# Cross attention scores: one plain fp32 matmul over 64 rows for two fp32r matmuls of high and low parts

### What does this kernel compute?

```python
def _L0_xattn_ref(x, memories, ln_g, ln_b, Wq, Wkv, Wm, Wo, bo):
    # x (4, 512, 256) after a layer norm, memories (4, 1024, 256), DIM_HEAD = 64
    xn = (x - mu) * jax.lax.rsqrt(var + EPS) * ln_g + ln_b
    q = _split_heads(xn @ Wq)
    kv = xn @ Wkv
    k = _split_heads(kv[..., :INNER])
    v = _split_heads(kv[..., INNER:])
    mem = _split_heads(memories @ Wm)
    k = jnp.concatenate([k, mem], axis=2)
    v = jnp.concatenate([v, mem], axis=2)
    dots = jnp.einsum('bhid,bhjd->bhij', q, k) * scale
    attn = jax.nn.softmax(dots, axis=-1)
    out = jnp.einsum('bhij,bhjd->bhid', attn, v)
    ...
    return out @ Wo + bo
```

### Which lines change?

The tiles `q_dup` and `k_st2` with the high and low parts, and the operations that write them, are gone. `q_f` holds the scaled queries in fp32, and the scores are one plain fp32 matmul for each chunk, over the 64 rows of the unit's head. The scores of units 0 and 1 of the next pair are both computed behind the weighing, ahead of the output projection. The next pair's own values are projected between the last transposes instead of behind the first scores, and VectorE instead of ScalarE copies them out.

```diff
-        q_dup = sb("q_dup", [P, 2, 2, S], F32R, ctx=ctx_b)
-        k_st2 = sb("k_st2", [P, 2, KEYS], F32R, ctx=ctx_b)
+        q_f = sb("q_f", [P, S], ctx=ctx_b)
...
ScalarE
-                def k_high(n):
-                    a.activation(k_st2[0:64, 0, :], ps[0:64, 0:3, :], ACT.Copy).then_inc(b_khi_act, 1)
-
                 def q_out(n):
                     a.wait_ge(b_pq, n + 1 + 1)
-                    for h in range(2):
-                        for half in range(2):
-                            a.activation(q_dup[64 * half:64 * half + 64, h, 0, :], ps[64 * h:64 * h + 64, 3, :],
-                                         ACT.Copy, scale=DB ** -0.5).then_inc(b_hi, 1)
-
-                def vf_out(n):
-                    a.wait_ge(b_pv_ps, n + 1 + 1)
-                    a.activation(v_b[:, 0:4, :], ps[:, 5, :].rearrange("p (a n) -> p a n", a=4), ACT.Copy).then_inc(b_v_f, 1)
+                    a.activation(q_f[:, :], ps[:, 3, :], ACT.Copy, scale=DB ** -0.5).then_inc(b_q, 1)
 
                 def act_pair(i, following):
                     exp(i, 0)
+                    exp(i, 1)
                     v_out(i, 1)
-                    exp(i, 1)
                     v_out(i, 2)
                     exp(i, 2)
...
VectorE
-                def k_out_dve(n):
...
-                def q_out_dve(n):
...
+                def own_v_out(n):
+                    v.wait_ge(b_pv_ps, n + 1 + 1)
+                    v.wait_ge(b_out, n + 1)
+                    v.tensor_copy(v_b[:, 0:4, :], ps[:, 5, :].rearrange("p (a n) -> p a n", a=4)).then_inc(b_v_f, 1)
+
+                def first_units(n):
+                    own_v_out(n)
+                    rowmax(n, 0)
+                    rowmax(n, 1)
+                    inverse_b(n, 0)
 
                 def dve_pair(i, b, following):
-                    rowmax(i, 1)
-                    inverse_b(i, 0)
                     rowmax(i, 2)
                     inverse_b(i, 1)
...
                     if following:
-                        k_out_dve(i + 1)
-                        q_out_dve(i + 1)
-                        rowmax(i + 1, 0)
+                        first_units(i + 1)
...
TensorE
                     for c in chunks:
-                        for part in range(2):
-                            last = pe.matmul(ps[:, 3 * (u % 2) + c, :], q_dup[:, h, part, qt * P:(qt + 1) * P],
-                                             k_st2[:, h, c * 512:(c + 1) * 512], start=part == 0, stop=part == 1)
+                        last = pe.matmul(ps[:, 3 * (u % 2) + c, :], q_f[64 * h:64 * h + 64, qt * P:(qt + 1) * P],
+                                         kv_f[64 * h:64 * h + 64, c, :], start=True, stop=True)
...
                 def first_scores(n):
-                    pe.wait_ge(b_khi_act, n + 1 + 1)
-                    pe.wait_ge(b_lo, n * 6 + 6 + 1)
+                    pe.wait_ge(b_kv, n * 3 + 3 + 1)
+                    pe.wait_ge(b_q, n + 1 + 1)
                     scores_b(n, 0)
+                    pe.wait_ge(b_v_f, n + 1 + 1)
+                    pe.wait_ge(b_o, n + 1)
+                    scores_b(n, 1)
 
                 def pe_pair(i, following):
-                    pe.wait_ge(b_v_f, i + 1 + 1)
-                    pe.wait_ge(b_o, i + 1)
-                    scores_b(i, 1)
+                    scores_b(i, 2)
                     turn(i, -1, (1,))
-                    scores_b(i, 2)
                     turn(i, -1, (2,))
...
                     turn(i, UNITS - 2, (2,))
+                    if following:
+                        project_v(i + 1)
                     turn(i, UNITS - 1, (0, 1))
...
                     if following:
                         first_scores(i + 1)
-                        project_v(i + 1)
                     pe.wait_ge(b_o, i + 1 + 1)
```

More of the change, by code:

```diff
@@ L269, in build @@
         b_pq, b_pk, b_pv_ps, b_v_f = counter("b_pq"), counter("b_pk"), counter("b_pv_ps"), counter("b_v_f")
-        b_hi, b_lo, b_kv, b_vtr, b_v = counter("b_hi"), counter("b_lo"), counter("b_kv"), counter("b_vtr"), counter("b_v")
-        b_khi_act, b_khi_dve = counter("b_khi_act"), counter("b_khi_dve")
+        b_q, b_kv = counter("b_q"), counter("b_kv")
         b_s, b_max, b_exp, b_rinv, b_prob = counter("b_s"), counter("b_max"), counter("b_exp"), counter("b_rinv"), counter("b_prob")
@@ L751, in act_pair @@
                     if following:
-                        k_high(i + 1)
                         q_out(i + 1)
@@ L756, in act_pair @@
                     a.activation(oT[:, :], ps[:, 4, :], ACT.Copy).then_inc(b_o, 1)
-                    if following:
-                        vf_out(i + 1)
                 for c in range(3):
                     kf_out(0, c)
-                k_high(0)
                 q_out(0)
-                vf_out(0)
                 with a.Fori(0, B * PAIRS - 1) as i:
@@ L1043, in dve_pair @@
                     v.wait_ge(b_x, i + 1 + 1)
-                k_out_dve(0)
-                q_out_dve(0)
-                rowmax(0, 0)
+                first_units(0)
                 with v.Fori(0, B * PAIRS - 1) as i:
```

### Where does the old version spend its time?

One profiled execution on the slowest core, in us unless ns is written; L12 is line 12 of the kernel. 1 busy time (PEld: TensorE's weight loads), 2 busy tenths in 40 slices (PEclk: granted clock), 3 DMA queues, 4 the chain that ended last, 5 costly groups with the idle time before them and its releaser, 6 DMA issues.

```text
span 2553.7 us, 35321 instructions
## 1 busy us (share of the span) xinstructions
PE 2108.2 (83%) x11502; PEld 1435.4 (56%) x11502; DVE 1466.5 (57%) x2142; ACT 1267.2 (50%) x2388; POOL 727.8 (28%) x779
## 2 busy tenths in 40 slices
PE   3437777757999999999999999999999997738881
PEld 2225665534566665665665665665665664537880
DVE  3877767745565565565565565555655657920005
ACT  1226666624566566566565565565665662202220
POOL 1233344324232232232232232232232320022223
PEclk8659999978999999999999999999999998859995
DMA  1000000010010110110110100100100101017882
GB/s 56 0 0 0 0 0 0 0 56 25 27 53 27 29 51 27 35 45 27 47 33 27 53 27 27 53 27 27 53 27 27 53 2 55 0 50 282 296 284 87
DMA packets 75273, 127.38 MB, mean 50 GB/s; under 512 B 7664, under 2 KB 59504, under 8 KB 69360
## 3 DMA queue, kind: packets, MB, share of 16 engines
q1 hardware_dynamic: 67088, 71.52, 8.9%
q0 software_dynamic: 8160, 55.54, 6.2%
HBM read 116.82 MB, written 10.22 MB: 50 GB/s over the span
## 4 chain that ended last, share of the span: by engine, by line
PE 64%; DVE 14%; issue 9%; ACT 6%; DMA 3%; POOL 2%; SPq 1%; DVEq 1%; POOLq 0%; ACTq 0%
PE ps L1449 14%; PE ps L1500 13%; PE ps L1424 12%; PE ps L1394 9%; ACT prob_a L651 4%; PE ps L1644 3%; DMA ys<-sorted_y 2%; DVE nmax L989 2%; PE ps L1509 2%; PE ps L1413 2%; DVE nmax_a L930 2%; PE ps L1357 2%; PE ps L1338 2%; DVE x_sb L1041 2%; PE ps L1306 1%
## 5 line engine op out<-in xcount | busy, mean ns | idle before, releaser
L520 POOL TENSOR_SCALAR prob<-prob,rinv 128x1536 f32<-128x1536 f32 x256 | 396.4, 1549 | 1083.6 <-DVE rinv L994 1083.6
L989 DVE TENSOR_REDUCE nmax<-ps 128x1 f32<-128x1536 f32 x256 | 447.4, 1749 | 192.6 <-PE ps L1424 176.5
L1424 PE MATMUL ps<-k_st,q_dup 128*128 128x512 f32 x1536 | 465.5, 422 | 51.0 <-ACT prob L702 46.3
L1449 PEld LDWEIGHTS ps<-ident,prob 128*128 128x128 f32 x3072 | 361.7, 141 | 189.0 <-issue 100.4
L1449 PE MATMUL ps<-ident,prob 128*128 128x128 f32 x3072 | 444.9, 277 | 10.4 <-ACT probT L713 8.4
L702 ACT ACTIVATE prob<-ps,nmax 128x1536 f32<-128x1536 f32 x256 | 394.5, 1541 | 82.1 <-DVE nmax L989 82.1
L713 ACT ACTIVATE probT<-ps 128x512 f32<-128x512 f32 x512 | 288.4, 595 | 170.8 <-PE ps L1449 170.0
L999 DVE COPY probT<-ps 128x512 f32<-128x512 f32 x256 | 177.0, 691 | 296.7 <-PE ps L1449 296.7
L1500 PE MATMUL ps<-probT,v_b 128*64 128x512 f32 x1536 | 344.0, 597 | 0.0
L1424 PEld LDWEIGHTS ps<-k_st,q_dup 128*128 128x128 f32 x1536 | 261.3, 190 | 123.6 <-ACT prob L702 54.1
L1500 PEld LDWEIGHTS ps<-probT,v_b 128*64 128x64 f32 x1536 | 104.5, 137 | 194.0 <-issue 188.4
(11 more groups left out here) (205 smaller groups left out, 2900.4 us busy)
## 6 DMA issues: line engine op xcount, KB each, us to landing
memT<-in_ctxT SPq DMA_DIRECT2D x32, 1024.0 KB, 5.6
wq_s<-in_b_wq SPq DMA_DIRECT2D x32, 128.0 KB, 2.2
wk_s<-in_b_wk SPq DMA_DIRECT2D x32, 128.0 KB, 2.3
wm_s<-in_b_wm SPq DMA_DIRECT2D x32, 128.0 KB, 2.8
wv_s<-in_b_wv SPq DMA_DIRECT2D x32, 128.0 KB, 5.5
wo_s<-in_b_wo SPq DMA_DIRECT2D x32, 128.0 KB, 2.0
sorted_y<-zeros SPq DMA_DIRECT2D x1, 2944.0 KB, 11.0
ys<-sorted_y SPq DMA_DIRECT2D x23, 128.0 KB, 3.1
```

What stands on the lines that cost most here:

```text
L520: g.tensor_scalar(prob[:, u % NPROB, :], prob[:, u % NPROB, :], rinv[:, u:u + 1], 1.0, ALU.mult, ALU.mult)\
L989: v.tensor_reduce(nmax[:, u:u + 1], ps[:, 3 * (u % 2):3 * (u % 2) + 3, :] .rearrange("p a n -> p (a n)"), AX, ALU.max, negate=True).then_i ...
L1424: last = pe.matmul(ps[:, 3 * (u % 2) + c, :], q_dup[:, h, part, qt * P:(qt + 1) * P], k_st2[:, h, c * 512:(c + 1) * 512], start=part == 0, ...
L1449: last = pe.transpose(ps[:, 6 + cc % 2, m * P:(m + 1) * P], src, ident[:, :])
```

### How fast was the old version?

| | before |
|---|---|
| median time | 2554.99 us |
| profiled execution, its own time | 2555.57 us |
| span of the profiled execution | 2553.7 us |
| PE busy | 2108.2 us (83%) |
| DVE busy | 1466.5 us (57%) |
| ACT busy | 1267.2 us (50%) |
| POOL busy | 727.8 us (28%) |
| granted TensorE clock from 1000 to 1500 us | 1.00 |
| PE busy in the same 500 us | 481.27 us |

### Did it help?

New time over old: 1.1353, so slower.

The changed kernel takes 2904.23 us (median of 4 runs) against 2557.48 us before in the same session. The ratio is 1.1353, with a 95% interval from 1.1301 to 1.1405: about 347 us slower.

A forecast was written before the change was run, and what follows sets the result against it. TensorE was taken to bound the kernel. Plain fp32 scores would add 255 us and the new order at the seam save 64 us, net 191 us more: 2745 us, with a range of 2705 to 2785 us.

The forecast's parts named there:

- The arithmetic: Scores on TensorE: six fp32 records of 0.43 us per unit, 2.58 in place of 1.59 us; 255 us more over the run.
- I expect 64 rows to take as long: Score matmuls: a record contracting 64 rows takes the 0.43 us of 128 rows, as the 512 columns are streamed either way.
- The seam: Between pairs: the new order hides TensorE's idle, 51.0 us over the run, and perhaps 0.4 us a pair more; gains 64 us.
- The opposite case: Scores: 64-row records stream in half the time, 0.215 us, and the kernel takes about 2490 us; chance of faster 0.06.

### Why the direction was right and the time was not

The kernel became 347 us slower (2904.23 against 2557.48 us). Three steps add up to that, each measured by a kernel of its own (the last row was timed in the session of the 2557.48 us, the others in one of their own):

| step | time after it | us | a pair |
|---|---|---|---|
| before | 2556.43 | | 47.36 |
| new order at the seam (where one pair ends and the next begins) alone, scores still of high and low parts | 2525.91 | -31 | -1.06 |
| scores as plain fp32, over 128 rows with the other head's queries zero | 2756.84 | +231 | +7.44 |
| scores over the head's 64 rows: the change as made | 2904.23 | +147 | +3.95 |

**The arithmetic: right.** The forecast said that a plain fp32 matmul of 512 columns is two records of 0.43 us, against two fp32r records of about 0.26, 8.0 us a pair, all on TensorE's path. With 128 rows it cost 7.44 us a pair, and this is the main cause of the slowdown: 231 us. TensorE was already at work in all of a unit, so the work that fell away on VectorE (busy 1466.5 to 1273.9 us) and ScalarE could not pay for it. A unit in mid-pair took 14.53 / 5 = 2.91 us in the kernel before and 3.89 with 128-row fp32 scores, 0.98 us more where 1.0 was forecast; the 7.44 is counted from a kernel that already had the new order and still waited 0.42 us a pair for an exponential, and the longer scores covered that wait, so it is a little less than eight times 0.98. The Trainium skill gives four passes for true fp32 (FP8 and Floating Point Precision, TensorE Precision Notes); the trace agrees, since two records of 0.43 us are 0.86 us for 512 columns, and at 2.4 GHz that is 2064 clocks, four for each column.

**The step that failed: "I expect 64 rows to take as long".** That holds for one record: twelve 64-row records in a row took 5.34 us, 0.43 each and 0.18 at the borders. It does not hold for the kernel, which changes between 64-row scores and 128-row transposes four times a unit: the sum had no term for the change. The weights of the next shape were not loaded behind the running matmul: the first load of the transposes started together with its matmul, after 0.76 us without a load, where with one shape it started 0.42 us ahead. A change cost 0.174 us: with the scores and transposes of a unit cut into smaller pieces, ten more changes a pair, the pair of the 64-row kernel rose from 57.69 to 59.43 us, and the same reordering with 128-row scores left it at 53.75 (53.74). The 23 changes a pair that 128-row scores avoid make 4.0 us by that price, and 3.95 were measured. Filling the other head's 64 rows with zeros took the kernel from 2904.23 to 2756.84 us, which lies in the forecast's range of 2705 to 2785. So of the miss of 159 us (2904 against 2745) 147 are this step, and 12 are left over from the two other terms, below.

It was there to be read before the change. In the kernel before, the weighing runs in 128x64 tiles, and four transposes between its two halves hold TensorE for 0.58 us (1210.24 to 1210.82), while the same four between projections in 128x128 tiles hold it for 0.43 us (1294.32 to 1294.75):

```profile
1210.24 0.66 PE L1449 MATMUL ps<-ident,prob 128*128 128x128 f32 x4
1210.82 7.09 PE L1500 MATMUL ps<-probT,v_b 128*64 128x512 f32 x32
...
1294.32 0.60 PE L1449 MATMUL ps<-ident,prob 128*128 128x128 f32 x4
1294.75 1.88 PE L1394 MATMUL ps<-memT,wm_s 128*128 128x512 f32 x4
```

**Part of the missed term is the clock.** In the first pair of the changed kernel TensorE had run twelve 64-row score records at a granted clock of 1.00 and waited 0.94 us for an exponential when the clock fell to 0.50, 1.2 GHz, at about 603 us. It stayed there while 64-row scores and transposes alternated without a gap, and rose at about 654 us, as the next projections, 128 rows deep, began (654.09). In the 64-row kernel with more tile changes the same happened from 610 to 660 us (projections at 660.03). With 128-row fp32 scores the same wait of 0.94 us was followed by no fall. In the kernel before and in the one with only the seam changed, a longer wait for the low parts left the clock at 0.50 when the 128-row fp32r scores began, but there it was 1.00 from 609 us on, 5 us after the first scores (603.72 us in the kernel before). From the first scores to the first output projection the changed kernel took 28.0 us more than the one with zeros; less 3.95 us for the tile changes, some 24 of the 147 us went with the clock. While the scores of the later pairs ran it stayed at 1.00, with 64 rows too, so 64-row scores do not lower it by themselves. That they keep it from rising once it has fallen fits all six traces, but no run isolated it.

**The seam: right in direction, half in size.** The forecast gave the new order 64 us, 2.0 us a pair. Alone it gained 31 us, 1.06 a pair: 1.28 us at the seam, as the wait for an exponential shrank from 1.5 to 0.42 us and did not vanish, less 0.28 us given back in the five units behind, where ScalarE is busy for 13.49 of 14.81 us (that this is why is not shown). With fp32 scores that wait vanished. How the two terms share this depends on which is put in first; together they cost 6.38 us a pair, where 6.0 were forecast. That is luck in part: the gain was put too high by 0.94 us and the cost by 0.56, and the two misses nearly cancel, to 12 us over the run.

**The opposite case did not come.** It was that a 64-row record might stream in half the time and the kernel end near 2490 us; 512 columns took 0.43 us with 64 rows as with 128.

### What carries over to other kernels?

Where TensorE sets the pace, price a matmul by the distance between starts of the same record form in a row, and add a term for each change of tile shape between neighbours: here 0.17 us, more than one 128x128 transpose (0.11 us). If a 64-row contraction must stand between 128-row work, try padding it with zeros to 128 rows: here the padded record took the same 0.43 us and kept the shape. Work taken from VectorE and ScalarE bought nothing here, as TensorE had next to no idle time to give back. The fastest of the kernels, at 2525.91 us, kept the fp32r scores and took only the new order at the seam. Running the 64-row scores of both heads beside each other was not tried.

### What did the runs show of the hardware that was not expected?

- A change between 64x128 and 128x128 tiles cost 0.174 us of TensorE time at a granted clock of 1.00; doubling the rows of an fp32 record of 512 columns cost none (0.43 us both).
- In the first pair of both kernels with 64-row scores TensorE, busy for all of 10 us at a time, was granted only 0.50 of its clock for about 50 us. With 128-row scores it was 1.00 from 610 us on in all four kernels, also in the two where it stood at 0.50 when the scores began.
